# Graph network: attention's chain spread over more steps, and the layers' small sums added four groups at a time

### What does this kernel compute?

```python
# layers 0 and 1/2, for each basis b with a coefficient by edge type
msg = sum(c[etype, b] * (h[src] @ basis[b]) for b in bases)
h = tanh(segment_sum(msg, dst) + h @ loop_w + bias)      # layer 0: no tanh
...
s = einsum('edh,edh->eh', q[row], k[col])                # attention: row = src, col = dst of the call
m = segment_max(s, row)
p = exp(s - m[row])
z = segment_sum(p, row)
out = segment_sum((p / z[row])[:, None, :] * v[col], row)
x = layernorm(x + out)
```

### Which lines change?

In the layers four groups share a PSUM bank (`SUMS`), and DVE adds the four in a row, in every fourth slot, four slots later than before for the first of them; the lags of what follows in a tile grow by four slots. In attention the four node sums of a batch share a bank, the scores are copied to SBUF, the scans of the second pass have a buffer of their own, and the chain of a batch is spread over steps k + 1 to k + 4. The last block of the cut below is DVE's step in its new order, without the lines of the old one, which stand in the listing above; PE and ACT are ordered anew to match.

```diff
+SUMS = 4
+ADD_LAG = SUMS + 3
+PRODUCT_LAG = ADD_LAG
-TURN_AHEAD, COPY_AHEAD = 5, 2
-TANH_LAG, STD_LAG, NORM_LAG = 5, 8, 10
-SPLIT_LAG = (10, 11, 11, 12, 12)
+TURN_AHEAD, COPY_AHEAD = 1, -2
+TANH_LAG, STD_LAG, NORM_LAG, DONE_LAG = 9, 12, 14, 18
+SPLIT_LAG = (14, 15, 15, 16, 16)
...
-POST_AT = [math.ceil(r / 4) + 1 for r in READY4]
+POST_AT = [math.ceil(r / 4) + 4 for r in READY4]
...
-    END = NG + 24
+    END = NG + 28
...
         def sums(l, g, landed):
-            if g >= PB:
-                pe.wait_ge(s_added, g - PB + 1)
+            if g >= PB * SUMS and g % SUMS == 0:
+                pe.wait_ge(s_added, g - (PB - 1) * SUMS)
+            at = g % SUMS * width
...
-                last = pe.matmul(p_g[:, g % PB, 0:width], G[:, c % GRING, :], S[:, c % (SRING * GR), 0:width],
+                last = pe.matmul(p_g[:, g // SUMS % PB, at:at + width], G[:, c % GRING, :], S[:, c % (SRING * GR), 0:width],
...
-                if (t := tile_at(l, i - 3)) is not None:
+                if (t := tile_at(l, i - PRODUCT_LAG)) is not None:
                     product(l, t)
...
         def add(l, g):
-            dve.wait_ge(s_mm, g + 1)
+            dve.wait_ge(s_mm, (g // SUMS + 1) * SUMS)
...
-                if 0 <= i - 3 < l.ng:
-                    add(l, i - 3)
+                if 0 <= i - ADD_LAG < l.ng and (i - ADD_LAG) % SUMS == 0:
+                    for g in range(i - ADD_LAG, i - ADD_LAG + SUMS):
+                        add(l, g)
...
         def window_sums(q):
-            if q >= 2:
-                pe.wait_ge(s_add, q - 1)
+            if k >= 2:
+                pe.wait_ge(s_add, 4 * (k - 1))
+            at = j * 2 * WA
...
+        def scores_copy(k):
+            act.wait_ge(s_sT, k + 1)
+            if k >= 2:
+                act.wait_ge(s_d, k - 1)
+            act.activation(sT[:, k % 2, :], p_sT[:, 0:P], ACT.Copy).then_inc(s_sTc, 1)
...
         def values(q):
-                              bc(p_bk[:, j * QC * HEADS:(j + 1) * QC * HEADS].rearrange("p (c h) -> p c h", h=HEADS), 2, HD),
+                              bc(ps[:, k % 2, j * QC:(j + 1) * QC, :], 2, HD),
...
         def add(q):
-            dve.wait_ge(s_mm, q + 1)
+            dve.wait_ge(s_mm, 4 * k + 4)
...
+                if batch(k - 1):
+                    products(4 * k - 1, landed)
+                    head_part(4 * k - 1)
+                for t in in_step(k - 1):
+                    outputs(t)
+                if batch(k - 1):
+                    head_sums(k - 1)
+                if batch(k - 2):
+                    row_max(k - 2)
+                if batch(k):
+                    products(4 * k, landed)
+                    head_part(4 * k)
+                if batch(k - 1):
+                    chunk_max(k - 1)
+                if batch(k - 3):
+                    values(4 * k - 12)
+                if batch(k + 1):
+                    one_hots(k + 1)
+                if batch(k):
+                    products(4 * k + 1, landed)
+                    head_part(4 * k + 1)
+                if batch(k - 4) and k > 4:
+                    fade_log(k - 4)
+                if batch(k - 3):
+                    values(4 * k - 11)
+                if batch(k - 2):
+                    segment_max(k - 2)
+                if batch(k - 4):
+                    if k > 4:
+                        rescale(k - 4)
+                    add(4 * k - 16)
+                    add(4 * k - 15)
...
+                if batch(k):
+                    products(4 * k + 2, landed)
+                    head_part(4 * k + 2)
+                if batch(k - 3):
+                    values(4 * k - 10)
+                if batch(k - 4):
+                    add(4 * k - 14)
+                    add(4 * k - 13)
+                if batch(k - 3):
+                    values(4 * k - 9)
```

More of the change, by code:

```diff
@@ L133, in room @@
     return P * 2 * (2 + done) - W
-TURN_AHEAD, COPY_AHEAD = 5, 2
-TANH_LAG, STD_LAG, NORM_LAG = 5, 8, 10
-SPLIT_LAG = (10, 11, 11, 12, 12)
+SUMS = 4
[4 more added lines that the diff above has]
+SPLIT_LAG = (14, 15, 15, 16, 16)
 TWOS = [range(t, min(t + 2, NT)) for t in range(0, NT, 2)]
-DENSE = sorted((READY_H[two[-1]] + 14 + j, u, j) for u, two in enumerate(TWOS) for j in range(DBLK))
+DENSE = sorted((READY_H[two[-1]] + DONE_LAG + j, u, j) for u, two in enumerate(TWOS) for j in range(DBLK))
 DENSE_AT = {}
@@ L513, in sum_layers @@
         Layer(2, d["h"], idx2, "tanh_res", 4, 6, [w_basis[:, 1, b, :] for b in range(4)], w_loop[:, 1, :],
-              b_rows[:, D:2 * D], H, XA, NGH + 34),
+              b_rows[:, D:2 * D], H, XA, NGH + 38),
     ]
@@ L638, in sums_body @@
                 sp.dma_start(HT, a["x_turned"]).then_inc(s_xin, 16)
-            work_at = sorted([(l.ready[t] + 14, 0, t) for t in range(NT)]
+            work_at = sorted([(l.ready[t] + DONE_LAG, 0, t) for t in range(NT)]
                              + [(slot_of(l, pair_slot(l, p)), 1, p) for p in pairs_of(l)]
@@ L677, in last_body @@
             region = d["h"][bass.ds(out_at, NP), :]
-            work_at = sorted([(l.ready[t] + 14, 0, t) for t in range(NT)]
-                             + [(l.ready[TWOS[t // 2][-1]] + 14 + DBLK, 1, t + AB) for t in range(NT - AB)]
+            work_at = sorted([(l.ready[t] + DONE_LAG, 0, t) for t in range(NT)]
+                             + [(l.ready[TWOS[t // 2][-1]] + DONE_LAG + DBLK, 1, t + AB) for t in range(NT - AB)]
                              + [(fetch_slot(n) - 9, 2, n) for n in range(3, NPART)])
@@ L1375, in add @@
                 off = dve.snap(regs[j], min_val=0, max_val=BMAX)
-                if (g + 1) // PG > 0:
-                    dve.wait_ge(s_blk, (g + 1) // PG)
+                if (n := (g // SUMS * SUMS + ADD_LAG - 2) // PG) > 0:
+                    dve.wait_ge(s_blk, n)
             else:
@@ L1388, in add @@
                 dve.wait_ge(s_clr, l.n + 1)
-            dve.wait_ge(s_mm, g + 1)
+            dve.wait_ge(s_mm, (g // SUMS + 1) * SUMS)
             place = agg[:, 0:l.nb, bass.ds(off, W)]
-            dve.tensor_tensor(place, place, p_g[:, g % PB, 0:l.nb * W].rearrange("p (b w) -> p b w", w=W),
+            at = g % SUMS * l.nb * W
+            dve.tensor_tensor(place, place, p_g[:, g // SUMS % PB, at:at + l.nb * W].rearrange("p (b w) -> p b w", w=W),
                               ALU.add).then_inc(s_added, 1)
@@ L1622, in sums_body @@
                     coef_eq(s)
-                if 0 <= i - 3 < l.ng:
-                    add(l, i - 3)
+                if 0 <= i - ADD_LAG < l.ng and (i - ADD_LAG) % SUMS == 0:
+                    for g in range(i - ADD_LAG, i - ADD_LAG + SUMS):
+                        add(l, g)
                 if l.mixed and i >= PG and i % PG == 1 and i // PG <= NBLK:
-                    block_add(l, i // PG - 1, i - 3)
+                    block_add(l, i // PG - 1, min(l.ng, (i - ADD_LAG - 1) // SUMS * SUMS + SUMS) - 1)
                 if l.n < 2:
@@ L1836, in attention @@
     FB = sb("FB", [P, 2, P])
+    FS = sb("FS", [P, 2, P])
+    sT = XH[:, NT + CB + 4 + OR:NT + CB + 6 + OR]
     R0 = sb("R0", [1, 2, HEADS, CB + 1])
@@ L1843, in attention @@
     ic = sb("ic", [P, 2])
-    M = sb("M", [P, 2, P])
+    M = sb("M", [P, 3, P])
     Dt = sb("Dt", [P, P])
@@ L1864, in attention @@
     p_w = psum("p_w", [P, 2, 512])
-    X_COL, X_DIF, X_OUT = 256, 258, 128
+    X_COL, X_DIF, X_OUT = 256, 4 * 2 * WA, 128
     s_lay, s_keep = sem("s_lay2"), sem("s_keep")
@@ L1871, in attention @@
         sem(f"a_{k}") for k in ("fb", "rows", "r0", "pen", "scan", "carry", "r2", "cols", "ic", "fb2", "m", "d"))
-    s_ex, s_bk, s_ps, s_df, s_a1, s_al, s_rsc, s_pv, s_mm, s_add = (
-        sem(f"a_{k}") for k in ("ex", "bk", "ps", "df", "a1", "al", "rsc", "pv", "mm", "add"))
+    s_ex, s_bk, s_ps, s_sTc, s_a1, s_al, s_rsc, s_pv, s_mm, s_add = (
+        sem(f"a_{k}") for k in ("ex", "bk", "ps", "sTc", "a1", "al", "rsc", "pv", "mm", "add"))
     s_z1, s_z2, s_ot, s_po, s_y, s_bs, s_ba, s_std, s_rs, s_done = (
@@ L1887, in batch @@
         return 0 <= k < KB
-    STEPS = range(-1, KB + 3)
-    DVE_STEPS = range(-2, KB + 3)
+    STEPS = range(-2, KB + 6)
     def passes(eng, ns, turn, body):
@@ L1929, in body @@
             sp.wait_ge(s_lay, 2)
-            for k in range(-2, KB + 3):
+            for k in STEPS:
                 if batch(k + 2):
@@ L1975, in rows @@
             pe.wait_ge(s_fb, k + 1)
+            if k > 0:
+                pe.wait_ge(s_ic, k)
             pe.transpose(p_sm[0:1, 0:P], FB[:, 0, P - 1:P], ident)
@@ L1985, in difference @@
             pe.wait_ge(s_m, k + 1)
-            pe.matmul(p_sm[:, X_DIF:X_DIF + 1], con[:, C_SL:C_SL + P], M[:, (k - 1) % 2, P - 1:P], start=True,
+            if k >= 2:
+                pe.wait_ge(s_add, 4 * (k - 1))
+            pe.matmul(p_w[:, k % 2, X_DIF:X_DIF + 1], con[:, C_SL:C_SL + P], M[:, (k - 1) % 3, P - 1:P], start=True,
                       stop=False)
```

(139 more changed lines are left out.)

### Where does the old version spend its time?

The page is one execution under the profiler, slowest core; times in us unless marked ns, Lnnn a source line. Parts: engine busy times, 40 slices in busy tenths (PEclk is TensorE's granted clock), DMA queues, the critical chain, the costliest instruction groups (busy, mean ns, idle before and its releaser), DMA issues.

```text
span 2548.1 us, 36081 instructions
## 1 busy us (share of the span) xinstructions
PE 1733.2 (68%) x10130; PEld 1387.3 (54%) x10160; DVE 1500.6 (59%) x4761; ACT 1127.4 (44%) x2223; POOL 1423.8 (56%) x1482
## 2 busy tenths in 40 slices
PE   3667877777487888884688888986135465565566
PEld 2555656655366667664566666754124444454456
DVE  5555555555366776675366656667345565665666
ACT  2234544545466656664344444433433342443433
POOL 6666666665466666653566656602755555555540
PEclk9995555556688999887789998988555555555555
DMA  5121221212133332323322323322544344344340
GB/s 150 46 74 47 74 73 48 73 47 68 40 82 85 86 111 58 110 83 98 90 85 87 109 85 108 96 81 63 164 130 120 112 132 123 110 134 119 114 117 6
DMA packets 171436, 231.76 MB, mean 91 GB/s; under 512 B 48220, under 2 KB 123983, under 8 KB 170980
## 3 DMA queue, kind: packets, MB, share of 16 engines
q0 software_dynamic: 53376, 123.02, 17.3%
q1 hardware_dynamic: 116710, 104.76, 13.6%
q10 hardware_dynamic: 1154, 1.67, 0.2%
HBM read 196.52 MB, written 36.08 MB: 91 GB/s over the span
## 4 chain that ended last, share of the span: by engine, by line
PE 38%; another core or an unknown queue 21%; issue 16%; ACT 12%; DVE 10%; SPq 2%; DVEq 1%; DMA 1%; ACTq 0%
PE p_g L795 10%; PE p_d L807 5%; PE p_d L918 5%; PE p_g L905 4%; PE p_d L847 4%; ACT oht L2071 2%; PE p_o L828 2%; PE p_g L881 2%; PE p_g L888 1%; DVE Sb L1399 1%; DVE S L1364 1%; ACT oht L2077 1%; ACT L2118 1%; PE p_d L774 1%
## 5 line engine op out<-in xcount | busy, mean ns | idle before, releaser
L728 POOL DMA_INDIRECT G<-h_d,idx x624 | 609.9, 977 | 425.9 <-issue 157.3
L1950 POOL DMA_INDIRECT G<-kv_d,idx x416 | 398.1, 957 | 327.5 <-DVE PV L2256 174.0
L728 POOL DMA_INDIRECT G<-in_x,idx x416 | 401.4, 965 | 225.5 <-issue 105.7
L795 PE MATMUL p_g<-S,G 128*128 128x96 f32 (+1 forms) x2080 | 406.2, 329 | 165.0 <-issue 161.5
L795 PEld LDWEIGHTS p_g<-S,G 128*128 128x128 f32 x2080 | 381.4, 248 | 246.3 <-issue 207.6
L1391 DVE TENSOR_TENSOR agg<-agg,p_g 128x96 f32 (+1 forms) x520 | 119.9, 231 | 336.0 <-remote 238.1
L918 PE MATMUL p_d<-Sb,kv_s 128*128 128x288 f32 x728 | 245.2, 457 | 74.0 <-ACT kv_s L1135 39.1
L1482 DVE TENSOR_TENSOR work<-work,p_d 128x312 f32 (+1 forms) x416 | 179.1, 465 | 160.6 <-remote 104.5
L1364 DVE SCALAR_TENSOR_TENSOR S<-con,rel,shared 128x96 f32<-128x96 f32 (+1 forms) x1040 | 261.3, 292 | 0.4 <-issue 0.2
L1143 ACT ACTIVATE work<-con,lo_f 128x128 bf16<-128x128 f32 x416 | 143.0, 392 | 263.1 <-remote 144.4
L807 PE MATMUL p_d<-work 128*128 128x312 bf16 (+1 forms) x832 | 201.8, 372 | 58.5 <-issue 33.2
(11 more groups left out here) (315 smaller groups left out, 3194.6 us busy)
## 6 DMA issues: line engine op xcount, KB each, us to landing
dst_b<-in_dst_row SPq DMA_DIRECT2D x104, 240.0 KB
work<-A_d SPq DMA_DIRECT2D x25, 800.0 KB
A_d<-work SPq DMA_DIRECT2D x12, 1600.0 KB
G<-h_d,idx POOLq DMA_INDIRECT x624
G<-in_x,idx POOLq DMA_INDIRECT x416
kv_s<-low_d SPq DMA_DIRECT2D x52, 128.0 KB
G<-kv_d,idx POOLq DMA_INDIRECT x416
kv_s<-low_d SPq DMA_DIRECT2D x52, 96.0 KB
```

Source lines behind the costliest of these rows:

```text
L728: pool.indirect_dma_start(G[:, n % GRING, :], None, l.table, bass.IndirectOffsetOnAxis(ap=l.places[:, c:c + 1], axis=0)).then_inc(s_arr[i ...
L795: last = pe.matmul(p_g[:, g % PB, 0:width], G[:, c % GRING, :], S[:, c % (SRING * GR), 0:width], start=(k == 0), stop=(k == GR - 1))
L1950: pool.indirect_dma_start(G[:, c % KRING, :], None, d["kv"], bass.IndirectOffsetOnAxis(ap=idx[:, c:c + 1], axis=0)).then_inc(s_arr[c // QC ...
```

### How fast was the old version?

| | |
|---|---|
| time, median of 3 runs | 2543.58 us (2542.76 to 2546.12) |
| the profiled execution | 2549.88 us, its span 2548.1 us |
| PE, weight loads, DVE, ACT, GpSimd busy | 68%, 54%, 59%, 44%, 56% of the span |
| layer 0; layer 1; layer 2; attention, by the gathers | from 5, 660, about 1200 and 1785 us on |

### What was expected?

The prediction took attention to be bounded by a chain of waits inside each step, not by an engine. From 2543.6 us it subtracted 120 us for attention and 55 us for the layers: 2368 us, between 2285 and 2450 us.

### Did it help?

Slower: a run takes 0.95% more time than it did.

The changed kernel takes 2566.71 us (median of 10 runs, 2565.39 to 2575.19) beside 2544.98 us of the kernel before: a ratio of 1.0095, 95% interval 1.0083 to 1.0108, so 21 to 27 us slower.

A forecast was written before the change was run, and what follows sets the result against it.

The forecast's parts named there:

- Attention is bounded by a chain inside each step.: Attention: waits of DVE, ACT and GpSimd, not an engine, make the step 27.3 us; the new order removes them.
- What is left below is GpSimd, 20.3 us a step.: Attention: with the waits removed, 16 gathers and their issue remain, 20.3 us a step.
- Values held three steps in a ring of four batches.: Attention: gathers start with less lead, so the step is estimated at 21.5 us.
- Three more steps of draining cost 25 us.: Attention: about three more steps of draining cost 25 us, against 145 us from some 25 full steps.
- a sixth of the 336 us: Layers: of 336 us of waiting before an addition, 55 us are saved, with longer drains in it.
- the coupling by counts: Layers: adding four groups together loosens PE and DVE, but counting keeps them coupled; the estimated gain is 55 us.
- The way to the other side: Attention: GpSimd waits for values every step, step stays near 27.3 us; with longer drains about 2600 us in all; chance 0.09.

### Why was the prediction wrong?

**The main cause.** Nothing was gained because the step of attention, 27.1 us, is set by GpSimd's gathers and not by the chain that was cut, and most of the 22 us lost is a pipeline that fills later. The 16 gathers of a batch run back to back (a burst, 20.3 us in the changed kernel). In the course of it PE's instructions and results fall behind (ACT got the turned weights 12 us after PE's record of them); so the values, which free slots for the next gathers, come only after the burst, and GpSimd waits 6.9 us more. With the gathers of attention left out after the first 64 the step fell from 27.1 to 16.9 us in the old order, and to 17.0 to 17.5 us in the new one. The new order left the step as it was and filled the pipeline later. The gathers and ACT's copies of the weights, before and after (shortest, median, longest in ns; start of the first and of the last):

```profile
L1950 POOL DMA_INDIRECT G<-kv_d,idx x416: 943/949/1652, 1785.2 to 2474.0; - x139
L2108 ACT ACTIVATE ps<-p_bk x26: 257/258/278, 1879.8 to 2521.2; 128x128 f32<-128x128 f32 x26
...
L1957 POOL DMA_INDIRECT G<-kv_d,idx x416: 942/946/1492, 1788.9 to 2492.9; - x139
L2125 ACT ACTIVATE ps<-p_bk x26: 258/277/278, 1899.0 to 2534.6; 128x128 f32<-128x128 f32 x26
```

The copy of the first weights starts 110.1 us after the first gather instead of 94.6 us, 15.5 us more. All that follows is shifted by it: from the first gather to the last 704.0 us instead of 688.8, and 74 us from there to the end in both. With the attention part alone the kernel took 1.0050 (1.0032 to 1.0069) of the time before, about 14 us more.

**"Attention is bounded by a chain inside each step."** This is the step that failed: taking the waits out of the chain was to bring the step to 21.5 us, and it stayed at 27.1 us. The waits were there (9.0 us of DVE, 14.8 us of ACT), but they were an effect: what was waited for had long been recorded on PE. In a step of the kernel before, PE's record of the turned row maxima ended at 2076.9 us and ACT took them at 2087.6, after the burst of gathers:

```profile
2076.51 0.42 PE L1977 MATMUL p_sm<-con,FB 128*1 128x128 f32 x1
...
2084.12 0.95 POOL L1950 DMA_INDIRECT G<-kv_d,idx  x1 [0.30 <-issue]
2087.61 0.27 ACT L2081 ACTIVATE R<-p_sm 1x128 f32<-1x128 f32 x1 [14.84 <-remote]
```

The new order turned these waits into ACT's 16.4 us for the weights turned back. The wait's releaser was printed as "remote" in the view of waits, which told that the profile had no producer for it; it was read as the length of the chain. The trace of the kernel before held a second sign: the last gather ended at 2474.9 us, and the step that followed, with the same chain and as many loads and matmuls on PE as a step of 27 us (184), took 17.2 us.

**"What is left below is GpSimd, 20.3 us a step."** The size of the burst was right, 16 gathers in 20.3 us. Taken as a floor that the step could reach, it was wrong, since PE catches up around the pause of GpSimd. In one step of the changed kernel the burst ran from 2066.6 to 2086.9 us, and from 2079.7 to 2089.6 us PE started only 18 loads and matmuls; then it started several in each us until some 12 us into the next burst. With 360 gathers let loose in the changed kernel, so that GpSimd waited for no batch, the copies of the weights came up to 250 us apart and the kernel took 2796.8 us. The pause looked like slack, and without it PE does not keep up.

**"Values held three steps in a ring of four batches."** Gathers were to start with less lead and cost 1.2 us a step. GpSimd now waits once a step, 6.8 us (75.1 / 11), instead of twice for 7.5 us together. The step did not change by it.

**"Three more steps of draining cost 25 us."** From the last gather to the end both kernels take 74 us; the cost of the longer pipeline came at the start, 15.5 us.

**The layers, "a sixth of the 336 us".** The wait left the additions (336.0 to 93.1 us) and stands before the additions of counts (160.6 to 319.7 us), before the factors `S` (0.4 to 33.0 us) and the factors of the blocks (13.4 to 46.0 us): 510 us in all before, 492 us after. The prediction named the coupling by counts and yet granted 55 us. With the layers' part alone the kernel took 0.999 (0.9969 to 1.0011) of the time before: nothing.

**The way to the other side.** The prediction's rival, with a chance of 0.09, had the step stay near 27.3 us and the longer pipeline cost time, about 2600 us in all. That came true, at a lower price. Its reason did not: too little room for gathers was to make GpSimd wait for the values, but the step was as long before, with more lead, and without any wait for the values it got longer. The direction was foreseen, the cause was not.

**Open.** The two parts together cost 0.95% on one chip, 0.50% and nothing on another; the missing 0.45% are not explained. In the two profiled executions, whose spans differ by 19.0 us, attention's first gather comes 3.7 us later (1788.9 and 1785.2 us), so a part of it may stand ahead of attention. How gathers hold PE up (memory ports, the descriptors' path, semaphores) was not separated. The Trainium skill, DMA: Bandwidth & Descriptors, section SWDGE vs HWDGE vs iDMA, states that GpSimd writes the descriptors of its own DMAs to rings in SBUF; no run here shows whether that is the place.

### What carries over to other kernels?

Before cutting a chain of waits, ask of its longest wait whether the producer's record ended long before it; if so, look for what holds the producer up, since a new order may only move the wait, as here from 14.8 us in one place to 16.4 us in another. Leave out the suspected traffic in one stage and look at the step: here it fell from 27.1 to 17 us in both orders, so the chain was worth nothing. Look also at the last steps of a stage, after the suspected engine has ended: here 17.2 us. Idle time of a gathering engine is not a reserve while its gathers hold up others; and a longer pipeline costs a later filling, here 15.5 us, whether it pays or not.

### What did the runs show of the hardware?

In a run whose last 360 gathers of attention waited for no batch, GpSimd issued indirect gathers of 1,024-byte rows, most of them every 1.25 us, and PE started one weight load or matmul in 1.40 us, whatever its size; a result reached ACT 88 us after its record. In the changed kernel itself PE started 18 loads and matmuls in the 9.9 us around the end of a burst, and results reached other engines 10 to 12 us after their records. The granted clock was 0.50 with and without gathers. From 2100 to 2200 us of the run with free gathers DVE did nothing at all, and the DMA engines were 35% busy. In the layers, whose gathers fetch rows of 512 bytes, PE was not brought down like this; a stretch of the changed kernel (busy us of PE, weight loads, DVE, ACT and GpSimd, then PE's granted clock, DMA share and GB/s):

```profile
832.00:896.00 64.00, 52.13 (x331) 43.75 (x329) 46.27 (x147) 39.84 (x78) 41.02 (x42) 0.92 0.31 85
```

PE was busy 52.1 of 64 us there, at a granted clock of 0.92 and with a gather in 1.5 us in the mean; what makes the difference was not tried.
